# First layer's per-edge phase: direction components applied after the value projection, destination selection by comparing node numbers

### Which function is being tuned?

```python
# s (E,64), v (E,32,3): source projection + destination projection, per edge
# y0 (E,), y1 (E,3): edge_attr_4; w_*: rbf @ W_rbf, per edge
out_s = concat([w_ss * s * y0, w_vv0 * (einsum('eci,ei->ec', v, y1) / SQRT3)])          # 96
out_v = concat([(w_sv * s)[:, :, None] * y1[:, None, :],                                # 64 x 3
                w_vs * v * y0,                                                          # 32 x 3
                w_vv1 * (cross(v, y1) / SQRT2)], axis=1)                                # 32 x 3
# then: attention logits from leaky_relu(out_s @ W_alpha), softmax over the edges of a node,
# value scalars silu(out_s @ Ws_val), value vectors (out_v contracted with Wv_val) * sigmoid gate,
# weighted sums into the destination node
```

### What does the change do?

The first 64 of the 128 rows of the vector projection no longer see three blocks of `w_sv * s * y1`. The 64 columns are projected once for each edge ("rest", 32 columns), ScalarE copies that out of PSUM, GpSimd multiplies it by the three direction components, and VectorE adds the product to the projected remainder before the gate. A tile has three feature blocks of 128 columns instead of four. The other part: the one-hot destination matrix of a chunk is no longer built by VectorE, turned by TensorE and copied by ScalarE, but compared by GpSimd, already turned, against a row of destination numbers spread to 64 partitions by DMA; the destination window is 64 neighbouring rows loaded by a direct DMA of SyncE, not 32 gathered ones. The score mask of all tiles is made once before the loop. A check that every chunk spans at most 64 nodes is added. Some weights and buffers change their place in memory, and 12 semaphores are added.

```diff
@@ attention_tiles_phase, attention_window_phase
+                link(red(chunk_low[:], by_chunk(span[:, 0:TILES]), AX.X, ALU.max))
+                link(red(chunk_high[:], by_chunk(span[:, TILES:2 * TILES]), AX.X, ALU.max))
+                link(tt(chunk_high[:], chunk_low[:], chunk_high[:], ALU.add))
+                link(red(chunk_fits[:], chunk_high[:], AX.X, ALU.max))
+                link(ts(chunk_fits[:], chunk_fits[:], float(SPAN - 1), None, ALU.is_le))
+                link(tt(fits[:], fits[:], chunk_fits[:], ALU.mult))
+                ts(m.chunk_base[:], chunk_low[:], fits[:, 0:1], -1.0, ALU.mult, ALU.mult)
...
-                tt(m.rel[:, 0:CH * TPC], m.dst_f[:], m.tile_base[:], ALU.subtract).then_inc(s["made"], 1)
+                tt(rel[:], m.dst_f[:], m.tile_base[:], ALU.subtract).then_inc(s["made"], 1)
+                dve.wait_ge(s["made"], 1)
+                link(tt(m.miss[:], m.iota[:, 0:TW].unsqueeze(1).to_broadcast([P, TILES, TW]),
+                        rel[:].unsqueeze(2).to_broadcast([P, TILES, TW]), ALU.not_equal))
+                ts(m.miss[:], m.miss[:], -2 * BIG, None, ALU.mult)
+                ts(m.chunk_nodes[:], m.chunk_base[:], m.rows[:, 4:5], None, ALU.add).then_inc(s["made"], 1)
@@ attention_edge_phase: SyncE
+                def load_row(c, b):
+                    sp.dma_start(dst_row[b][:], io["dst_rows"][bass.ds(c, 1), :].to_broadcast([SPAN, TPC * P])
+                                 ).then_inc(row_loaded[b], 16)
+                def load_window(c, b):
+                    first = sp.value_load(m.chunk_first[0:1, bass.ds(c, 1)], min_val=0, max_val=NP - SPAN)
+                    sp.dma_start(dst_win[b][:], m.dst_ext[bass.ds(first, SPAN), :]).then_inc(win_loaded[b], 16)
@@ GpSimd
-                    pool.wait_ge(s["win_ready"], c + 1)
-                    nc.gpsimd.indirect_dma_start(
-                        out=dst_win[b][0:WS, :], out_offset=None, in_=m.dst_ext,
-                        in_offset=IndirectOffsetOnAxis(ap=win_col[b][:], axis=0)).then_inc(gathered[b], 16)
...
+                def select(c, use, b, b2):
+                    pool.wait_ge(row_loaded[b], (use + 1) * 16)
+                    if not isinstance(c, int) or c >= 2:
+                        pool.wait_ge(s["dst_psum"], c * 2 - 2)
+                    pool.wait_ge(s["column_ready"], c + 1)
+                    pool.sem_inc(s["turns"], 1)
+                    nc.gpsimd.tensor_scalar(onehotT[b2][:], dst_row[b][:], column[b][:, 0:1], None,
+                                            ALU.is_equal).then_inc(s["spans_ready"], 1)
+                def spread(c, b8, b2):
+                    pool.wait_ge(s["rest_ready"], c * 2 + 2)
+                    pool.wait_ge(s["v_added"], c + 1)
+                    nc.gpsimd.tensor_tensor(
+                        spread_v[b2][:].rearrange("p t (d c) -> p t d c", d=3),
+                        rest[b2][:].unsqueeze(2).to_broadcast([P, TPC, 3, V]),
+                        ycol[b8][:].rearrange("p (t k) -> p t k", k=NY8)[:, :, 1:4].unsqueeze(3).to_broadcast([P, TPC, 3, V]),
+                        ALU.mult).then_inc(s["spread_ready"], 1)
                 for b in range(NB):
                     gather(b, 0, b)
+                for b in range(NB):
+                    select(b, 0, b, b % 2)
                 def body(i, j):
                     c = i * 8 + j
+                    spread(c, j % 8, j % 2)
                     if remaining(c) >= NB:
                         gather(c + NB, i * 2 + j // NB + 1, j % NB)
+                        select(c + NB, i * 2 + j // NB + 1, j % NB, j % 2)
@@ ScalarE
-                def turned_onehot(k, c, b2, buf):
-                    act.wait_ge(s["turned"], k + 1)
-                    if not isinstance(c, int) or c >= 2:
-                        act.wait_ge(s["dst_psum"], c * 2 - 2)
-                    nc.scalar.copy(onehotT[b2][0:WS, :], p_turn[buf][0:WS, :]).then_inc(s["turned_copied"], 1)
...
+                    for half in range(2):
+                        nc.scalar.copy(rest[b2][:].rearrange("p (h k) v -> p k h v", k=2)[:, half],
+                                       p_turn[half][:, XW:XW + 2 * V].rearrange("p (h v) -> p h v", v=V)
+                                       ).then_inc(s["rest_ready"], 1)
@@ VectorE
-                def find(c, b8):
-                    if not isinstance(c, int) or c >= 8:
-                        dve.wait_ge(s["mask_ready"], c - 7 + 2)
-                    tt(block_of(b8), m.iota[:, 0:TW].unsqueeze(1).to_broadcast([P, TPC, TW]),
-                       m.rel[:, bass.ds(c * TPC, TPC)].unsqueeze(2).to_broadcast([P, TPC, TW]),
-                       ALU.is_equal).then_inc(s["onehot_ready"], 1)
...
-                def spread(b8, b2):
-                    tt(xs[b2][:, :, 0:3, 0:S], xs[b2][:, :, 4, 0:S].unsqueeze(2).to_broadcast([P, TPC, 3, S]),
-                       y_of(b8)[:, :, 1:4].unsqueeze(3).to_broadcast([P, TPC, 3, S]), ALU.mult)
...
-                    n1 = link.add(nc.vector.scalar_tensor_tensor(leak[:], alpha[b2][:], 0.2, alpha[b2][:],
+                    n1 = link.add(nc.vector.scalar_tensor_tensor(alpha[b2][:], alpha[b2][:], 0.2, alpha[b2][:],
                                                                  ALU.mult, ALU.max))
                     dve.wait_ge(s["gated"], c + 1)
                     n0 = link.add(ts(zz[:, :, 0:V], zz[:, :, 0:V], 0.5, 0.5, ALU.mult, ALU.add))
-                    dve.wait_ge(s["onehot_ready"], c + 1)
+                    link.wait(n1)
+                    n1 = link.add(tt(alpha[b2][:], alpha[b2][:], m.alpha[:].unsqueeze(1).to_broadcast([P, TPC, S]), ALU.mult))
+                    dve.wait_ge(s["spread_ready"], c + 1)
+                    tt(zz[:, :, 96:192], p_val[:, :, D:256], spread_v[b2][:], ALU.add).then_inc(s["v_added"], 1)
+                    link.wait(n1)
+                    n2 = link.add(red(score[:], alpha[b2][:].rearrange("p t (h a) -> p t h a", h=H), AX.X, ALU.add))
+                    link.wait(n2)
+                    link.wait(n0)
+                    dve.wait_ge(s["v_added"], c + 1 + 2)
+                    tt(zz[:, :, 96:192].rearrange("p t (d c) -> p t d c", d=3),
+                       zz[:, :, 96:192].rearrange("p t (d c) -> p t d c", d=3),
+                       zz[:, :, 0:V].unsqueeze(2).to_broadcast([P, TPC, 3, V]), ALU.mult).then_inc(s["z_ready"], 1)
                     dve.wait_ge(s["mask_ready"], c + 2)
-                    n3 = link.add(ts(miss[:], block_of(j % 8), 1.0, 2 * BIG, ALU.subtract, ALU.mult))
-                    link.wait(n1)
-                    n1 = link.add(tt(lean[:], leak[:], m.alpha[:].unsqueeze(1).to_broadcast([P, TPC, S]), ALU.mult))
-                    link.wait(n0)
-                    tt(zz[:, :, 96:192].rearrange("p t (d c) -> p t d c", d=3),
-                       zz[:, :, 0:V].unsqueeze(2).to_broadcast([P, TPC, 3, V]),
-                       p_val[:, :, D:256].rearrange("p t (d c) -> p t d c", d=3), ALU.mult).then_inc(s["z_ready"], 1)
-                    link.wait(n1)
-                    n2 = link.add(red(score[:], lean[:].rearrange("p t (h a) -> p t h a", h=H), AX.X, ALU.add))
-                    link.wait(n2)
-                    tt(masked[:], miss[:].unsqueeze(3).to_broadcast([P, TPC, TW, H]),
+                    tt(masked[:], m.miss[:, bass.ds(c * TPC, TPC), :].unsqueeze(3).to_broadcast([P, TPC, TW, H]),
                        score[:].unsqueeze(2).to_broadcast([P, TPC, TW, H]), ALU.add).then_inc(s["mask_ready"], 1)
@@ TensorE
-                def turn_onehot(k, c, b8, buf):
-                    pe.wait_ge(s["onehot_ready"], c + 1)
-                    pe.wait_ge(s["turned_copied"], k + 1)
-                    for t in range(TPC):
-                        last = turn(p_turn[buf][0:WS, t * P:(t + 1) * P], onehot[b8][:, t, :], m.ident[:])
-                    last.then_inc(s["turned"], 1)
...
-                def turn_tile(k, t, b2, buf):
-                    pe.wait_ge(s["turned_copied"], k + 1)
-                    for j in range(4):
-                        last = turn(p_turn[buf][:, j * P:(j + 1) * P], xs[b2][:, t, j, :], m.ident[:])
+                def turn_tile(T, t, b2):
+                    pe.wait_ge(s["turned_copied"], T + 1)
+                    for j in range(3):
+                        last = turn(p_turn[t % 2][:, j * P:(j + 1) * P], xs[b2][:, t, j * P:(j + 1) * P], m.ident[:])
                     last.then_inc(s["turned"], 1)
-                def values(k, t):
-                    pe.wait_ge(s["turned_copied"], k + 3)
-                    xt = xT[t % 2]
-                    mm(p_val[:, t, 0:D], xt[:, 3 * P:4 * P], m.att[:], start=True, stop=True)
-                    for d in range(3):
-                        last = mm(p_val[:, t, D + d * V:D + (d + 1) * V], xt[:, d * P:(d + 1) * P], m.val_v[:],
-                                  start=True, stop=True)
-                    last.then_inc(s["values_psum"], 1)
+                def values(T, t):
```

(82 more changed lines are left out.)

180 lines of the change are left out of this document (85 added, 95 removed).

### What did one profiled run look like?

One profiled execution on the slowest core, in us unless ns is written; L12 is line 12 of the kernel. 1 busy time (PEld: TensorE's weight loads), 2 busy tenths in 40 slices (PEclk: granted clock), 3 DMA queues, 4 the chain that ended last, 5 costly groups with the idle time before them and its releaser, 6 DMA issues. The chain is left out here.

```text
span 7573.7 us, 125303 instructions
## 1 busy us (share of the span) xinstructions
PE 6109.1 (81%) x32954; PEld 4584.7 (61%) x32954; DVE 4990.6 (66%) x10973; ACT 2867.6 (38%) x8147; POOL 4577.8 (60%) x3689
## 2 busy tenths in 40 slices
PE   3999999999994967999998799999755555555697
PEld 1888888888883863555556455555534444444586
DVE  4899899999995446666664666666444444444698
ACT  1555555656550433434442344444211111111233
POOL 1444444444436214777773477777338888888886
PEclk8899999999995988999997899999766666666799
DMA  3233333333322862333332233333256666666200
GB/s 131 75 81 82 82 80 83 84 84 81 82 76 75 226 187 74 68 68 68 68 68 59 77 71 71 70 71 71 59 154 90 89 89 89 88 90 89 39 17 21
DMA packets 528611, 629.86 MB, mean 83 GB/s; under 512 B 143218, under 2 KB 424666, under 8 KB 518786
## 3 DMA queue, kind: packets, MB, share of 16 engines
q0 software_dynamic: 256368, 324.06, 24.4%
q1 hardware_dynamic: 272018, 303.48, 13.0%
HBM read 411.13 MB, written 216.07 MB: 83 GB/s over the span
## 5 line engine op out<-in xcount | busy, mean ns | idle before, releaser
L285 POOL DMA_INDIRECT L_e_xj<-table,L_e_src_cols x1568 | 1595.9, 1018 | 576.3 <-issue 437.2
L948 POOL DMA_INDIRECT by_src<-L_e_message,L_e_index x784 | 1230.7, 1570 | 337.9 <-DMA by_src<-L_e_message,L_e_index 138.4
L386 PE MATMUL L_e_acc<-L_e_feat,L_e_onehot 128*128 128x384 f32 x3136 | 1221.2, 537 | 95.8 <-DVE L_e_feat L347 91.8
L386 PEld LDWEIGHTS L_e_acc<-L_e_feat,L_e_onehot 128*128 128x128 f32 x3136 | 610.4, 205 | 546.8 <-issue 266.6
L1012 PE MATMUL L_e_mixed<-L_e_same,L_e_weighted 128*120 128x128 f32 x1568 | 388.0, 426 | 684.8 <-DVE L_e_weighted L985 684.8
L1608 POOL DMA_INDIRECT L_ae_xj<-src_ext,L_ae_src_cols x784 | 781.7, 997 | 240.9 <-issue 240.2
L1012 PEld LDWEIGHTS L_e_mixed<-L_e_same,L_e_weighted 128*120 128x120 f32 x1568 | 328.8, 304 | 755.2 <-DVE L_e_weighted L985 755.2
L1604 POOL DMA_INDIRECT L_ae_dst_win<-dst_ext,L_ae_win x196 | 207.6, 1059 | 869.9 <-DMA L_ae_scal<-in_a 778.9
L363 PEld LDWEIGHTS L_e_wgt<-L_cl_fc,L_e_hidden 64*128 64x128 f32 x3136 | 502.4, 188 | 322.0 <-issue 318.8
L1933 PEld LDWEIGHTS L_ae_ps_val<-L_al_val_v,L_ae_xT 128*128 128x128 f32 x4704 | 633.7, 199 | 0.0
L363 PE MATMUL L_e_wgt<-L_cl_fc,L_e_hidden 64*128 64x192 f32 x3136 | 618.8, 338 | 0.0
(11 more groups left out here) (358 smaller groups left out, 14034.3 us busy)
## 6 DMA issues: line engine op xcount, KB each, us to landing
slots<-L_ae_stage SPq DMA_DIRECT2D x196, 320.0 KB, 3.2
L_ag_raw<-slots SPq DMA_DIRECT2D x49, 1280.0 KB
L_e_src_row<-in_src_rows SPq DMA_DIRECT2D x196, 256.0 KB, 3.6
L_e_xj<-table,L_e_src_cols POOLq DMA_INDIRECT x1568
L_e_window<-sums SPq DMA_DIRECT2D x196, 75.0 KB, 2.1
L_ae_xj<-src_ext,L_ae_src_cols POOLq DMA_INDIRECT x784
by_src<-L_e_message,L_e_index POOLq DMA_INDIRECT x784, 3.4
sums<-L_ut_tables SPq DMA_DIRECT2D x5, 2000.0 KB, 19.0
```

What stands on the lines that cost most here:

```text
L285: nc.gpsimd.indirect_dma_start(out=xj[b][:, t, :], out_offset=None, in_=table, in_offset=IndirectOffsetOnAxis(ap=src_cols[b][:, t:t + 1], ...
L386: mm = nc.tensor.matmul(acc[b2][:, 0:4 * MID], onehot[j % 2][:, t, :], feat[j % 2][:, t, :, :].rearrange("p k c -> p (k c)"), start=(j % G ...
L948: nc.gpsimd.indirect_dma_start(out=m.by_src[t], out_offset=IndirectOffsetOnAxis(ap=index[b][:, t:t + 1], axis=0), in_=message[b][:, t, :], ...
```

### How long did it take before?

| | |
|---|---|
| median of 3 runs | 7590.45 us (7581.91 to 7595.97) |
| profiled execution, own time | 7575.51 us |
| its span | 7573.7 us |
| busy, share of the span: PE, PEld, DVE, ACT, POOL | 81%, 61%, 66%, 38%, 60% |
| granted TensorE clock, mean | 0.849 |

### What happened to the run time?

New time over old: 0.9915, so faster.

| | before | after |
|---|---|---|
| median of 4 runs on one chip | 7586.18 us (7574.08 to 7595.97) | 7521.18 us (7520.60 to 7521.44) |
| ratio, 95% interval | | 0.9915 [0.9898, 0.9932] |
| span of the profiled execution | 7573.7 us | 7518.6 us |
| granted TensorE clock, mean | 0.849 | 0.857 |

What follows compares the result with a forecast made beforehand. The prediction took VectorE and TensorE as both nearly full, with VectorE the limit after the change. From 7590 us it took 155 us (196 x 0.79) and added 25 us of fixed cost: 7460 us, range 7370 to 7560 us.

Steps and rivals of the forecast that it cites:

- The forecast's reason: First layer's edge phase: both full engines get relief, VectorE 0.79 us less a chunk, 196 x 0.79 = 155 us.
- VectorE loses 0.79 us a chunk: VectorE, each chunk: spread product 0.95, mask subtraction 0.19 and comparison 0.19 us go, an addition of 0.54 us comes.
- VectorE then is the limit: First layer's edge phase: after relief on both engines VectorE sets the time, so 196 x 0.79 = 155 us are saved.
- TensorE loses 1.2 us: TensorE, each chunk: a quarter of the tile transposes (0.61 us) and all one-hot transposes (0.61 us) go.
- half the rows each, may overlap for a little more: TensorE's projections: two now use half the rows each and may overlap, a small further gain without a number.
- The GpSimd terms: GpSimd, each chunk: product about 0.9 us, comparison at most about 1.2, gathers 4.8 less one; under 7 of 9.8 us.
- The stated danger: GpSimd's spread product queues behind gathers, VectorE waits over 1 us a chunk: 7665 us; slower given 0.10.
- The fixed cost: Mask made once (8 us and some 5 more), a few reductions, first selection waiting for sixteen gathers: about 25 us together.
- the chunk's term: Edge phase: VectorE's saving of 0.79 us a chunk over 196 chunks, 155 us off the time.

### Why the time was right and most of its reasons were not

**The main cause of the outcome.** The kernel went from 7586 to 7521 us (ratio 0.9915 [0.9898, 0.9932]) because VectorE no longer pauses at the head of its loop of eight chunks, and that came from where the loop happens to stand in VectorE's instruction stream (instructions 323 to 665, before 339 to 705), not from the new way of computing. The pauses and their after-effects were some 114 us of the kernel before: its distances between chunks exceed their median by 118.2 us in all, and by 4.6 us with the loop moved and the pauses gone. The kernel before, moved by 112 idle instructions and otherwise unchanged, took 7483.65 us (0.9892 [0.9862, 0.9923]); the kernel after, moved by 44, took 7561.71 us (0.9990 [0.9973, 1.0008]), with the pauses back. The change's own work lost: +0.18 us in each of 195 distances of chunks is +35 us, and its fixed cost is +25 us. Against these 60 us stand the 120 us by which the stretched chunks went. The forecast's reason, less work on VectorE in each chunk, gave none of the gain; that the time fell into the range is luck.

**The step that failed first: the chunk was read as an average.** The forecast took 170 chunks in 1800 us, 10.6 us each, and found two nearly full engines. A usual chunk took 9.95 us; the rest was pauses. The row on the weighting (L1781), 59.3 us idle of which 54.1 us "issue", and the 167 packets of instructions on the page showed it before the change was made. In that kernel VectorE's instructions came anew in each pass: 109 packets more than after over 22 returns, five for each. The Trainium skill, "Runtime: NRT & Kernel Launch", § Instruction fetch mechanics, says that most engines hold 32 KiB of instructions (512), refilled in blocks of 16 KiB, and that a taken branch whose target isn't in the window of two pages stalls for the fetch. The runs agree in kind, with a pause of 1.35 or 2.57 us in the mean at each return; loops of 343 and 367 instructions stall only where an edge at 448 and one at 704 both lie inside them. They differ in the block: the packets of VectorE's queue were 8 KB, half of the block that the page states, and within a pass one came about every 128 instructions. The fetch itself is only part of the price: 56.6 us of pauses stand against the 118.2 us, and behind 16 of 22 of them TensorE ran at a granted 0.50 (1.2 GHz) for a time, ten microseconds in the one looked at.

**"VectorE loses 0.79 us a chunk": the operations went, the time came back.** The direction product (0.95 us), the mask (0.19) and a comparison went, the addition came at 544 ns as forecast. But the cross products rose from 550 to 807 ns, three in a chunk, +0.77 us, and the two weightings from 555 to 644 ns, +0.18 us: +0.95 us, more than was saved. In all, a usual chunk of 9.95 us was 9.63 us of work and 0.32 us of idle time for VectorE before (773.84 of 800 us busy in the kernel moved by 112), and 9.87 and 0.26 us after. Of the idle time after, 0.20 us a chunk is a term that the forecast put at nothing: the gating product, which used to come before the score reduction, now stands behind it and three semaphore waits and starts 0.21 us after its end; why it takes that long isn't shown. GpSimd is what slows the cross products. In the timeline of the kernel after, the cross products before the loop, where GpSimd's comparison overlaps them for 0.19 us alone, and those in it (start, us; "x3" means three operations in a row):

```profile
202.35 1.55 POOL L1650 TENSOR_SCALAR L_ae_onehotT<-L_ae_dst_row,L_ae_column 64x512 f32<-64x512 int32 x1 [3.44 <-issue]
...
203.71 1.49 DVE L1796 TENSOR_TENSOR L_ae_q<-L_ae_msg,L_ae_ycol 128x384 f32<-128x384 f32 x3
```

```profile
1084.05 2.31 DVE L1796 TENSOR_TENSOR L_ae_q<-L_ae_msg,L_ae_ycol 128x384 f32<-128x384 f32 x3
...
1084.50 2.35 POOL L1650 TENSOR_SCALAR L_ae_onehotT<-L_ae_dst_row,L_ae_column 64x512 f32<-64x512 int32 x1
```

The three cross products take 1.49 us nearly alone and 2.31 us under the comparison; with the comparison cut to 8 columns they were at 549 ns again, and with the direction product cut to a quarter as well the weighting was at 569 ns. The message sum, one of whose operands lies in PSUM, stayed: 615 ns before, 611 after, and 0.61 us at 1086.29 us, under the comparison. The Trainium skill, "SBUF — State Buffer", § Who interferes with whom, says just this: a VectorE instruction with two inputs in SBUF contends with a GpSimd instruction that reads SBUF, one with at most one such input doesn't, outside the modes that take two ports. The trace agrees, 807 against 550 ns and 611 against 615 ns.

**"VectorE then is the limit": it is, but a saving on it doesn't reach the time.** In the changed kernel VectorE is busy for 779 of 800 us and waits for TensorE for 7.7 us in 1800. With the comparison narrowed, VectorE's busy time fell from 779 to 743 us in 800, and the kernel stayed at 7519.85 us. With the direction product cut as well the kernel took 7437.79 us and a chunk 9.75 us, TensorE busy for 757 and VectorE for 742 of 800 us, each waiting for the other. So contention is worth at most 0.38 us a chunk, and without any of it the change would have brought 0.20 us a chunk, not 0.79. That with the comparison alone narrowed the chunk stayed at 10.13 us because VectorE's weighting, TensorE's transposes and projections, and VectorE's next sums wait for each other in a ring is argued from the new wait of VectorE for TensorE (0.49 us a chunk) and the longer weighting (759 ns); it wasn't tried.

**"TensorE loses 1.2 us": the transposes and one-hot turns went, the projections grew.** From the timelines of one usual chunk the transposes give 0.50 us and the one-hot turns 0.46 us, measured by what the stream advances, where the forecast took the sums of overlapping durations, 0.61 and 0.61. And "half the rows each, may overlap for a little more" had the wrong sign. The projections of one tile, before and after, from PE's timeline, the last line of each being what follows:

```profile
1088.70 0.54 PE L1931 MATMUL L_ae_ps_val<-L_al_att,L_ae_xT 128*128 128x160 f32 x2
1089.08 0.75 PE L1933 MATMUL L_ae_ps_val<-L_al_val_v,L_ae_xT 128*128 128x32 f32 x6
1089.66 0.31 PE L1947 MATMUL L_ae_ps_last<-ident,L_ae_exT 128*128 128x128 f32 x1
```

```profile
1085.35 0.54 PE L1934 MATMUL L_ae_ps_val<-L_al_att,L_ae_xT 128*128 128x160 f32 x2
1085.82 0.29 PE L1935 MATMUL L_ae_ps_turn<-L_al_val_v,L_ae_xT 64*128 64x32 f32 x1
1085.82 0.29 PE L1936 MATMUL L_ae_ps_val<-L_al_val_v,L_ae_xT 64*128 64x32 f32 x1
...
1086.16 0.43 PE L1937 MATMUL L_ae_ps_val<-L_al_val_c,L_ae_xT 128*128 128x64 f32 x2
1086.43 0.28 PE L1950 MATMUL L_ae_ps_last<-ident,L_ae_exT 128*128 128x128 f32 x1
```

From the first line to the last it is 0.96 us before and 1.08 us after: one product of 160 columns and three of 32 became 160, two half ones of 32 side by side, and 64, and got slower; why isn't shown. Over four tiles that is +0.48 us. In all, TensorE's busy time in a chunk fell by 0.25 us and not by 1.2, from 9.64 us (774.68 of 800 us in the kernel before, moved by 112) to 9.39 us, and its idle time, mostly waits for VectorE and ScalarE, rose from 0.32 to 0.74 us.

**The GpSimd terms.** The direction product was forecast at 0.9 us and took 0.83. The comparison was forecast at 1.2 us at most and took 2.29, and 1.55 where VectorE's cross products met only its end; GpSimd had the room (606 of 800 us busy), so its own length cost nothing, its company did. The gathers were taken as 4.8 us a chunk, where the 382.81 us in 800 and 10.6 us a chunk give 5.1; nothing hung on it. The stated danger, VectorE waiting for a late direction product, didn't come: VectorE never waited for it, and GpSimd waited for ScalarE's copy instead (250.9 us in 1800).

**The fixed cost.** Forecast at 25 us; the first row sum came 25.2 us later. That it fits so well is in part chance: in the two changed kernels with idle increments in their loops it came 19.4 and 19.7 us later. The mask took 6.69 and 3.43 us, against 8 and 5.

So 7460 against 7521 us hides larger errors: the chunk's term was -155 us and measured +35; -120 us of pauses wasn't in the sum at all. The first error is +190 us, the second -120 us; that they cancel in good part is the luck in this forecast.

### What carries over to other kernels?

Look at the distribution of the loop's period, not its mean: one long period in each pass, with "issue" before an operation at the loop's head and more instruction packets than the program is long, is a stall in instruction supply that any edit may bring or remove, so a difference of a per cent between two versions must be compared with the loop at a harmless place. Moving the loop of the kernel before gave at least as much (1.1%) as the change (0.9%). Work moved to GpSimd can lengthen VectorE's operations that read both operands from SBUF at that time; an operation with one operand in PSUM kept its time here.

### What did the runs show of the hardware that was not expected?

- VectorE's instructions come in packets of 8 KB, one for each 128 instructions, TensorE's in packets of 16 KB (56 packets, 0.92 MB). TensorE's loop is well over a thousand instructions long (1400 in the kernel before) and was not fetched again in any pass of it.
- GpSimd and VectorE slow each other: the comparison of 64 x 512 took 1.55 us before the loop, 2.29 us in the mean and 2.35 us beside the cross products; the cross products went up by 47%.
- 112 increments of a semaphore in a row took 10.7 us of VectorE's stream, 44 took 4.4 us: 0.10 us each. Three in each chunk didn't show in the time.
- Open: why the same kind of pause is 2.57 us in the one kernel and 1.35 us in the other. The traces show one difference: in the kernel before, two packets start behind the return (1012.7 and 1013.1 us) and the pause follows; in the kernel after, moved by 44, one does (1024.9 us), and the one ahead of it started before the return (1023.7 us).
